# Moving two of four fused-weight products and the last key maxima of a two-layer attention and wavelet kernel into its second stage

## The diff under test

The four products run in the order 0, 2, 1, 3. The first two stay behind steps 7 and 8 and the bias product comes behind step 9. The other two are issued around the transposes of vq between the stages, and their splits on ScalarE and VectorE come first in those engines' second-stage work. The key maxima of steps 10 to 18 are taken one per step of the loop, so that the doubled one at loop step 11 is gone; those of step 19 come in two halves behind the first stage, within `add_attention` of steps 0 and 1. In steps 6, 7 and 8 VectorE subtracts five tiles of ten and GpSimd five (before: four and six). Some buffers change places in memory so that what is read later is not overwritten.

```diff
--- before.py
+++ after.py
@@ -64,11 +64,14 @@
 FOLDS_AT = {**{s: (s - 2, s - 1) for s in range(2, S - 2, 2)}, S - 3: (S - 4,), S - 2: (S - 3,), S - 1: (S - 2,)}
 FOLDED = S // 2
 FIRST = 4
-HELP = {s: 4 for s in range(S)}
+HELP = {s: 5 if s in (6, 7, 8) else 4 for s in range(S)}
 FOLD_AT = {2: (0,), 3: (1,), 4: (2, 3), 5: (4,), 6: (5,), 7: (6,)}
-KEY_MAXIMA_AT = {**{s: (s,) for s in range(9)}, 9: (9, 10), 10: (11,), 11: (12, 13), **{s: (s + 2,) for s in range(12, S - 2)}}
+WEIGHT_ORDER = (0, 2, 1, 3)
+BIAS = len(WEIGHT_ORDER)
+EARLY_WEIGHTS = 2
+KEY_MAXIMA_AT = {**{s: (s,) for s in range(9)}, 9: (9, 10), **{s: (s + 1,) for s in range(10, S - 2)}}
 HIGH_AT = 2
-PRODUCT_AT = {7: 0, 8: 1, 9: 2, 10: 3, 12: 4}
+PRODUCT_AT = {7: 0, 8: 1, 9: BIAS}
 LAST_PARTS = ((0, 6), (6, 12), (12, GROWS))
 SUMS = GATES - 1 + len(LAST_PARTS)
 SPREAD_GATE = GATES - 2
@@ -181,16 +184,17 @@
 
         with ExitStack() as area:
             expo = [sb(f"expo{k}", [P, TILES, C], F32, area) for k in range(EXPOS - 1)] + [last_expo]
-            late_rows = sb("late_rows", [P, TILES, C + 2], F32, area)
+            last_rows = sb("last_rows", [P, TILES, C + 2], F32, area)
             run_max = sb("run_max", [P, C], F32, area)
             m_row = [sb(f"m_row{k}", [P, C], F32, area) for k in range(2)]
             vqT = sb("vqT", [P, CT, C + 1], F32, area)
-            last_rows = sb("last_rows", [P, TILES, C + 2], F32, area)
+            late_rows = sb("late_rows", [P, TILES, C + 2], F32, area)
+            fq_late = sb("fq_late", [P, 2, CT, C], F32, area)
+            wn = sb("wn", [P, CT, C], F32, area)
+            fq_early = sb("fq_early", [P, 2, CT, C], F32, area)
             early_rows = sb("early_rows", [P, TILES, C + 2], F32, area)
             fT = sb("fT", [P, 4, CT, C], F32, area)
-            fq = sb("fq", [P, 4, CT, C], F32, area)
             ftmp = sb("ftmp", [P, 4, CT, C], F32, area)
-            wn = sb("wn", [P, CT, C], F32, area)
             wt = sb("wt", [P, CT, C], F32, area)
 
 
@@ -225,11 +229,18 @@
         chunk_bank = (BANK[0:2], BANK[2:4])
         turned_bank = BANK[4]
         m_bank = BANK[5]
+        fq = (fq_early, fq_late)
         turned_view = turned_bank.rearrange("p (t n) -> p t n", t=CT)
         before_max = turned_view[:, :, P:P + 1]
         weight_bank = BANK[6]
         run_bank = BANK[7]
         group_bank = (weight_bank, run_bank)
+        product_bank = (weight_bank, weight_bank, weight_bank, run_bank)
+
+
+        def weight_part(k):
+            return WEIGHT_ORDER[k] // 2, WEIGHT_ORDER[k] % 2 * 2
+
         acc = (psum[:, 0:2, :], psum[:, 4:6, :])
         conv_bank = BANK[2:4]
         max_bank = BANK[6]
@@ -752,6 +763,12 @@
                                   ALU.max).then_inc(keymax_ready, 1)
 
 
+            def half_maxima(s, t):
+                half = dve.tensor_reduce(key_max[:, t, s, :], x_rows_of(s, t * JC, (t + 1) * JC), AX.X, ALU.max)
+                if t == CT - 1:
+                    half.then_inc(keymax_ready, 1)
+
+
             def low_key_maxima(g):
                 dve.wait_ge(key_hiT_ready, g + 1)
                 dve.tensor_tensor(key_maxT[KEY_LOW_AT:KEY_LOW_AT + GJ, g, :], group_bank[g][0:GJ, 0:C],
@@ -769,10 +786,10 @@
                                              op1=ALU.add).then_inc(merged, 1)
 
 
-            def low_weights(n):
-                t, q = n // 2, n % 2 * 2
-                dve.wait_ge(g_hi_ready, n + 1)
-                dve.tensor_tensor(g_lo[:, t, q:q + 2, :], weight_bank.rearrange("p (q o) -> p q o", q=2),
+            def low_weights(k):
+                t, q = weight_part(k)
+                dve.wait_ge(g_hi_ready, k + 1)
+                dve.tensor_tensor(g_lo[:, t, q:q + 2, :], product_bank[k].rearrange("p (q o) -> p q o", q=2),
                                   g_hi[:, t, q:q + 2, :].bitcast(F32), ALU.subtract).then_inc(g_ready, 1)
 
 
@@ -803,7 +820,7 @@
                 if s + 3 < S:
                     run_maxima(s + 3)
                     fold_run(s + 3)
-                if s in PRODUCT_AT and PRODUCT_AT[s] < 4:
+                if s in PRODUCT_AT and PRODUCT_AT[s] != BIAS:
                     low_weights(PRODUCT_AT[s])
                 help_shift(s + 2)
                 merge(s)
@@ -933,8 +950,11 @@
 
             for s in range(-1, S):
                 if s == -1:
-
-                    add_attention(0)
+                    low_weights(EARLY_WEIGHTS)
+                    half_maxima(S - 1, 0)
+                    add_attention(0, 0, 2)
+                    low_weights(EARLY_WEIGHTS + 1)
+                    add_attention(0, 2, JC)
                 elif s == 0:
                     add_attention(1, 0, 1)
                     low_out(0)
@@ -942,6 +962,7 @@
                     shift_keys(2, 0)
                     add_attention(1, 3, JC)
                     shift_keys(2, 1)
+                    half_maxima(S - 1, 1)
                     low_out(1)
                     shift_keys(2, 2)
                     for n in range(PIECES):
@@ -1073,7 +1094,7 @@
                 elif n < 6:
                     q = n - 2
                     pool.wait_ge(folded, 2)
-                    pool.tensor_tensor(fq[:, q], ftmp[:, q // 2 * 2], ftmp[:, q // 2 * 2 + 1],
+                    pool.tensor_tensor(fq[q // 2][:, q % 2], ftmp[:, q // 2 * 2], ftmp[:, q // 2 * 2 + 1],
                                        (ALU.add, ALU.subtract)[q % 2]).then_inc(folded, 1)
                 else:
                     pool.wait_ge(w_hi_ready, 1)
@@ -1156,16 +1177,16 @@
             act.activation(small[:, 0:10], small[:, 0:10], ACT.Sqrt).then_inc(root_ready, 1)
             act.activation(unused[:], vec[:, 0:1], ACT.Exp)
 
-            def high_weights(n):
-                t, q = n // 2, n % 2 * 2
-                act.wait_ge(weight_done, n + 1)
-                act.activation(g_hi[:, t, q:q + 2, :], weight_bank.rearrange("p (q o) -> p q o", q=2),
+            def high_weights(k):
+                t, q = weight_part(k)
+                act.wait_ge(weight_done, k + 1 + (k >= EARLY_WEIGHTS))
+                act.activation(g_hi[:, t, q:q + 2, :], product_bank[k].rearrange("p (q o) -> p q o", q=2),
                                ACT.Copy).then_inc(g_hi_ready, 1)
 
 
             def fused_bias():
                 act.wait_ge(norm_ready, 1)
-                act.wait_ge(weight_done, 5)
+                act.wait_ge(weight_done, EARLY_WEIGHTS + 1)
                 for t in range(CT):
                     act.activation(bias1[:, t:t + 1], weight_bank[:, t:t + 1], ACT.Identity, bias=bias1[:, t:t + 1],
                                    scale=weight_scale[:, t:t + 1]).then_inc(bias_steps, 1)
@@ -1358,6 +1379,8 @@
             for t in range(CT):
                 act.activation(by_parity(vq_hi[:, t, 0:C]), turned_vq(t), ACT.Copy, scale=gam[:, 0:1]).then_inc(
                     vq_hi_ready, 1)
+            for k in range(EARLY_WEIGHTS, BIAS):
+                high_weights(k)
 
             act.wait_ge(norm_ready, 1)
             act.wait_ge(bias_steps, CT)
@@ -1479,20 +1502,25 @@
         @block.tensor
         def _(pe):
 
-            def multiply_weights(n):
-                if n < 4:
-                    t, q0 = n // 2, n % 2 * 2
+            def multiply_weights(k):
+                if k < BIAS:
+                    t, q0 = weight_part(k)
                     pe.wait_ge(folded, 4 + q0)
                     pe.wait_ge(conv_loaded, 48)
-
-                    pe.wait_ge(g_ready, n)
+                    if k < EARLY_WEIGHTS:
+                        pe.wait_ge(g_ready, k)
+                    else:
+
+                        pe.wait_ge(bias_steps, CT)
+                        pe.wait_ge(key_maxT_ready, 1)
+                        pe.wait_ge(spread_used, 2 * PIECES - 1 + k - EARLY_WEIGHTS)
                     for q in range(2):
                         for m in range(CT):
-                            last = pe.matmul(weight_bank[:, q * C:(q + 1) * C], wn[:, m, t * P:(t + 1) * P],
-                                             fq[:, q0 + q, m, :], start=(m == 0), stop=(m == CT - 1))
+                            last = pe.matmul(product_bank[k][:, q * C:(q + 1) * C], wn[:, m, t * P:(t + 1) * P],
+                                             fq[q0 // 2][:, q, m, :], start=(m == 0), stop=(m == CT - 1))
                     last.then_inc(weight_done, 1)
                 else:
-                    pe.wait_ge(g_ready, 4)
+                    pe.wait_ge(g_ready, EARLY_WEIGHTS)
 
                     for t in range(CT):
                         for m in range(CT):
@@ -1558,6 +1586,8 @@
                 pe.wait_ge(select_ready, 2)
                 pe.wait_ge(key_maxT_ready, s // GROUP + 1)
                 if s < 3:
+                    if s == 2:
+                        pe.wait_ge(g_ready, BIAS)
 
                     pe.wait_ge(spread_used, max(0, s * PIECES + n - 1))
                 else:
@@ -1698,12 +1728,14 @@
                 last.then_inc(att_done, 1)
 
 
```

(2 more changed lines are left out.)

## The program it belongs to

```python
# layer 0: x is (4, 256, 160, 160); v = x as (B, C, N)
key_sm = softmax(v, axis=1)                     # over channels
q_sm = softmax(v, axis=2)                       # over positions
vq = einsum('bcn,bdn->bcd', v, q_sm)
out = gamma * einsum('bcn,bcd->bnd', key_sm, vq).reshape(B, C, H, W) + x
y = einsum('bchw,oc->bohw', out, conv_w) + conv_b
# layer 1
ll, lh, hl, hh = haar_dwt(y)
fused = relu(bn(conv1x1(concat(ll, lh, hl, hh), fusion_w)))
sp = sigmoid(conv7x7(concat(mean_c(fused), max_c(fused)))) * fused
ch = sigmoid(mlp(mean_hw(sp)) + mlp(max_hw(sp))) * sp
result = haar_idwt(relu(bn(conv1x1(ch, proj_w)))) + y
```

## Baseline

| | before |
|---|---|
| time, median of 3 runs | 679.06 us (678.17 to 679.22) |
| profiled execution | 678.93 us |
| its span, slowest core | 676.8 us (all cores 672.9 to 676.8) |
| mean granted TensorE clock, cores | 0.991 to 0.994 |
| PE busy | 643.7 us (95%) |
| DVE busy | 526.1 us (78%) |
| ACT busy | 406.9 us (60%) |
| POOL busy | 394.5 us (58%) |
| chain that ended last | PE 78%, DVE 12%, issue 3%, DMA 3%, ACT 2%, POOL 2% |

### Its profile

How to read it: one execution, slowest core, us unless ns; L and a number is a source line. 1 busy time by engine, 2 the same in 40 slices (tenths; PEclk the granted TensorE clock), 3 DMA queues, 4 the chain that set the end, 5 groups by cost and what they waited for, 6 DMA issues and landing times.

```text
span 676.8 us, 11800 instructions; the slowest of 8 cores (672.9 to 676.8 us)
## 1 busy us (share of the span) xinstructions
PE 643.7 (95%) x4409; PEld 617.6 (91%) x4409; DVE 526.1 (78%) x927; ACT 406.9 (60%) x601; POOL 394.5 (58%) x170
## 2 busy tenths in 40 slices
PE   0899999999997999999999999999999999999995
PEld 0788889989897999999999999999999999989994
DVE  5699988999985657666666676877686888889997
ACT  3555665657674666466566565684566744686663
POOL 0479998788986556263645546253635551018876
PEclk9999999999997999999999999999999999999998
DMA  8945543654443365757564635656474252399974
GB/s 238 274 126 156 156 155 116 189 164 156 152 159 111 124 227 165 232 157 233 156 194 131 204 108 197 222 158 234 156 252 153 91 159 91 88 332 299 319 286 194
DMA packets 69815, 123.73 MB, mean 183 GB/s; under 512 B 3632, under 2 KB 60352, under 8 KB 66304
## 3 DMA queue, kind: packets, MB, share of 16 engines
q1 hardware_dynamic: 68208, 120.86, 54.8%
q10 hardware_dynamic: 1552, 2.13, 1.2%
HBM read 96.70 MB, written 26.28 MB: 182 GB/s over the span
## 4 chain that ended last, share of the span: by engine, by line
PE 78%; DVE 12%; issue 3%; DMA 3%; ACT 2%; POOL 2%; SPq 0%; DVEq 0%; ACTq 0%
PE psum L1616 62%; PE psum L1536 8%; DVE key_max L751 4%; PE psum L1541 3%; DVE psum L721 2%; PE psum L1567 2%; DMA load_ring<-in_x_rows 1%; DMA early_rows<-in_x_rows 1%; POOL expo L1104 1%; DVE vqT L767 1%; PE psum L1696 1%; PE psum L1491 1%; DVE expo L746 1%; ACT expo L1189 1%; PE psum L1718 1%
## 5 line engine op out<-in xcount | busy, mean ns | idle before, releaser
L1115 POOL TENSOR_TENSOR key_lo<-load_ring,key_hi 128x1024 fp32r<-128x1024 f32 (+1 forms) x57 | 108.3, 1917 | 150.7 <-ACT key_hi L1251 150.7
L1616 PE MATMUL psum<-vq_hi,key_hi 128*128 128x258 f32 x380 | 109.4, 288 | 2.0 <-DVE vq_lo L831 1.5
L1616 PE MATMUL psum<-vq_lo,key_hi 128*128 128x258 f32 x380 | 107.8, 284 | 0.0
L1616 PE MATMUL psum<-vq_hi,key_lo 128*128 128x258 f32 x380 | 107.7, 283 | 0.0
L784 DVE TENSOR_TENSOR load_ring<-load_ring,psum 128x1024 f32<-128x1024 f32 (+1 forms) x60 | 62.2, 1039 | 43.3 <-PE psum L1567 42.9
L1616 PE MATMUL psum<-o_hi,g_hi 128*128 128x320 f32 x304 | 94.5, 311 | 0.0
L1616 PE MATMUL psum<-o_lo,g_hi 128*128 128x320 f32 x304 | 94.3, 310 | 0.0
L1616 PE MATMUL psum<-o_hi,g_lo 128*128 128x320 f32 x304 | 94.2, 310 | 0.0
L848 DVE SCALAR_TENSOR_TENSOR out<-psum,attn_inv,out 128x256 f32<-128x256 f32 x200 | 87.6, 480 | 3.5
L1121 POOL TENSOR_TENSOR o_lo<-out,o_hi 128x1280 fp32r<-128x1280 f32 x19 | 68.1, 3585 | 28.7 <-ACT o_hi L1262 28.7
L1251 ACT ACTIVATE key_hi<-load_ring 128x1024 fp32r<-128x1024 f32 (+1 forms) x57 | 51.6, 916 | 49.0 <-PE psum L1616 49.0
(11 more groups left out here) (244 smaller groups left out, 1790.2 us busy)
## 6 DMA issues: line engine op xcount, KB each, us to landing
out<-in_x_pos SPq DMA_DIRECT2D x20, 1280.0 KB, 7.2
load_ring<-in_x_keys SPq DMA_DIRECT2D x20, 1280.0 KB, 7.5
y_scratch<-y_out SPq DMA_DIRECT2D x20, 640.0 KB, 4.5
out<-result SPq DMA_DIRECT2D x19, 640.0 KB, 5.6
load_ring<-in_x_rows SPq DMA_DIRECT2D x8, 1280.0 KB, 7.9
late_rows<-in_x_rows SPq DMA_DIRECT2D x4, 1280.0 KB, 7.5
last_rows<-in_x_rows SPq DMA_DIRECT2D x4, 1280.0 KB, 8.1
more_y<-y_scratch SPq DMA_DIRECT2D x4, 1280.0 KB, 9.6
```

Source lines behind the costliest of these rows:

```text
L1115: pool.tensor_tensor(piece_of(by_place(key_lo_of(s)), n), piece_of(slot4(s % 2), n), piece_of(by_place(key_hi_of(s)), n).bitcast(F32), ALU ...
L1616: last = pe.matmul(dst, a, x, start=(i == 0 and a is a_hi and x is x_hi), stop=(i == len(pairs_) - 1 and a is a_lo))
```

## On the chip

Run time stayed within half a per cent, down by 0.32%.

| | before | after |
|---|---|---|
| time, median of 13 runs | 679.15 us | 676.79 us |
| ratio of the times, 95% interval | | 0.9968 (0.9959 to 0.9977) |
| span of the profiled execution | 676.8 us | 674.5 us |
| spans of the eight cores | 672.9 to 676.8 us | 671.7 to 674.5 us |

Two runs of the kernel before and one of the kernel after, far above the rest, are left out of the ratio. The change makes the kernel 2.4 us faster; 7.9 us were forecast, and the time lies above the range that was given.

A forecast was written before the change was run, and what follows sets the result against it. The prediction took TensorE and VectorE as nearly level in the first stage and TensorE as the second stage's bound. Savings of 5.7 us there and 2.2 us at the seam sum to 7.9, so 679.06 becomes 671.2 us, range 669.0 to 675.0.

The forecast's parts named there:

- The first stage: Before the seam, TensorE and VectorE nearly level: fewer products, shorter waits for channel maxima and for GpSimd save 5.7 us.
- two products removed from TensorE: First stage: TensorE loses two products of 1.73 us each where it is the limit or close to it, 3.5 us.
- waits for channel maxima: First stage: VectorE loses one reduction and two splits, so of TensorE's 1.7 us of these waits some 1.2 us should go.
- The third term: Steps 6 to 8: five shifted tiles instead of four shorten GpSimd's share, for which TensorE waits 1.3 us; counted 1.0 us.
- The seam: Between the stages: two products fill TensorE's idle time and the clock holds, giving 2.2 us.
- the two products would land in TensorE's idle time: Seam: of two products put into TensorE's 1.8 and 1.5 us idle, the first fits, the second overhangs by about 0.3 us.
- the granted clock would then not fall: Start of attention: with TensorE hardly idle at the seam, the lower clock's cost of about 2.5 us goes.
- The second stage, bound by TensorE, keeps what it gets: Second stage, after the seam: bound by TensorE, it was to keep the gains of 5.7 and 2.2 us.
- VectorE's new work there fits in front of the first attention result: Seam: a split and a half maximum on VectorE, about 2.1 us, fit before the first attention result with little to spare.

## Afterwards

### Why the prediction was wrong: the gains came, and a collision that it did not look for took most of them

**The main cause.** The second half of the last key maxima was put on VectorE just ahead of the low parts of block 1. That let GpSimd's half of the same low parts start 0.23 us before VectorE's, and VectorE's subtraction took 4.08 instead of 1.49 us. Everything behind it in VectorE's and ScalarE's order came late, TensorE waited 3.3 us for ScalarE to empty the bank of the fused output, and for some microseconds around the end of that wait it ran at the lower of its two clock levels. With that one line moved behind the third shifted key piece the kernel took 671.34 us instead of 676.79, so the place of the half maximum cost 5.5 us. With the line left in place and GpSimd made to wait for VectorE it took 672.09 us: 4.7 of the 5.5 us are the collision with what followed from it, and about 0.75 us goes with the 1.4 us that the half maximum itself takes on VectorE, of which 0.7 us reached TensorE as a wait. In the old kernel the moved halves alone made the time 684.69 instead of 679.01 us, by the same 4.08 and 3.3 us.

**The first stage: forecast 5.7 us, found about 5.** The prediction took 3.5 us for two products removed from TensorE, 1.2 us off its waits for channel maxima, and 1.0 us for five shifted tiles on VectorE instead of four. From the first weight product to the transposes of vq the median core took 109.8 instead of 114.0 us, 4.2 us less, where 4.7 were counted. The two products gave their 3.5 us. The waits for channel maxima were mis-sized: 1.0 of their 1.7 us stands in the first 60 us of either kernel, ahead of every product, and only the other 0.7 us could go; it went on all eight cores. The third term shows in TensorE's waits for GpSimd between 60 and 96 us of the span. With four shifted tiles they are 0.8 us a core, the mean over the 24 cores of three kernels (the old one, the one with dummy products, the one with the halves alone); with five they are 0.04 us, the mean over the 24 cores of the changed kernel and of the two made from it. The steps up to the first weight product ended 1.4 us earlier in the median, but there the cores of one kernel differ among themselves by 2 to 3.4 us, so more than 0.8 us is not shown, and the new share was not tried by itself.

**The seam: forecast 2.2 us, found.** The prediction said that the two products would land in TensorE's idle time and that the granted clock would then not fall. Both held: attention started at a granted clock of 1.00 instead of 0.50, and 72 attention matmuls took 8.74 instead of 11.41 us on the slowest core. With the half maximum moved out of the way, the two sections from the transposes of vq to the turn of the second key maxima took about 2 us less on the median core than in the old kernel. Dummy products at the same two places, put into the old kernel, made it 679.01 to 676.51 us, so 2.5 us come from keeping TensorE busy and from nothing else. The Trainium skill, "TensorE: Matmul & The Clock Gate", section "What's actually happening", describes the two levels of 1.2 and 2.4 GHz and that the engine drops to the lower one when it idles; the granted clock of this trace, 1.00 and 0.50, agrees.

**The step that failed.** "The second stage, bound by TensorE, keeps what it gets", together with "VectorE's new work there fits in front of the first attention result". That priced one of the two halves (1.4 us, in VectorE's idle 3.1 us) and left out the other, which the change puts into the first block of the second stage. TensorE was busy there in the profile before, and so the stretch was taken as safe; but TensorE's next bank was set free by ScalarE only just in time: in the trace before, ScalarE had kept the fused output by 236.51 us and TensorE began its next product into that bank at 236.57 us. The kept output was the last of a chain that ran from VectorE's low parts through the shifted piece, its exponential and two high parts. That chain had about 0.7 us of room, part of it between VectorE's shifted piece, done at 233.06 us, and ScalarE's exponential of it, begun at 233.26: VectorE 4.0 us late made TensorE wait 3.3 us, and 1.4 us late made it wait 0.7 us. It was also not asked what starts on GpSimd at that moment. Without that one placement the kernel took 671.34 us, against 671.2 forecast. That the two lie so close is partly luck, as the first stage gave about 5 us where 5.7 were counted.

**Why the subtraction became longer.** Both engines' operations read two tensors from on-chip memory. When GpSimd started at 223.64 and ended at 226.60 us, VectorE, started at 223.87, ended at 227.95: 1.35 us after GpSimd's end, which is close to its usual length of 1.48 us. By these times it stood until GpSimd was done, and then ran at its own speed; held back behind VectorE, GpSimd left it at 1.48 us. The order decides who pays: for block 0 VectorE came first and took its usual 1.48 us, while GpSimd's half took 3.80 instead of 2.96 us. The Trainium skill, "SBUF — State Buffer", section "Who interferes with whom", states the rule: a VectorE instruction with two SBUF inputs contends with a GpSimd instruction that reads SBUF, the port that they share is an exclusive lock, and the order of issue decides who is blocked. (SBUF is the on-chip memory.) The trace agrees, with 4.08 against 1.49 us. By the same section a reduction never contends. The trace agrees here too: with the half maximum moved, it ran from 225.66 to 227.14 us, wholly within GpSimd's subtraction from 224.68 to 227.82 us, and took its usual 1.48 us, while GpSimd took 3.14 us, as in the old kernel, where no reduction stood beside it.

**What the second clock drop cost.** On the median core the section from the first attention matmul to the turn of the second key maxima took 35.8 us with the collision and 30.8 us with the half moved, 5.0 us. The wait is 3.3 us of that; the rest, 1.7 us, goes with the lower clock: on every core the granted clock fell to 0.50 to 0.57 over 2 us behind the start of the wait. On the slowest core the half clock lasted longer, and the section took 36.9 us. In the old kernel with the halves alone six cores needed about 38 us for the section and two 35.4 and 35.7 us. On the six the clock fell to 0.50 to 0.53 over 2 us, on those two it stayed at 1.00, although they waited the same 3.3 us. What makes the difference between cores stays open.

### What to carry to other kernels

Before an operation is put into an engine's order, follow what stands behind it to the next wait of the engine that sets the time, even where that engine is busy throughout: a busy TensorE says nothing about how late its next input may come. Ask too which operation of the other engine of the pair VectorE and GpSimd it now meets; with two SBUF inputs on both, here a shift of 1.4 us turned the order round and made 1.49 us into 4.08. Work that fills TensorE's idle time at a seam can be worth more than its own length, as it also keeps the clock up: here 16 matmuls whose results are never read made the old kernel 2.5 us faster.

### What the runs showed of the hardware that was not expected

An operation that stands behind the other engine shows in the profile as a longer busy time, not as idle time with a releaser: VectorE's 4.08 us count as busy, and in the chain of waits 3.90 us of it read "issue":

```profile
223.95 0.02 DVE o_lo L872
223.97 3.90 issue
```

It is found by comparing the length of the same operation between places or kernels.

The clock: a wait of 0.7 us left it at 1.00, the 1.8 and 1.5 us before and behind the short transposes of vq brought it to 0.50, and one wait of 3.3 us brought it down on 14 of 16 cores (all eight of the changed kernel, six of eight of the old kernel with the halves moved) and left it at 1.00 on the other two.
